# The last mixture of experts in an order by pairs of blocks

## The diff under test

Every engine now goes through the loop by pairs. TensorE does the two first-layer halves of pair p, the two second-layer halves of pair p - 1, the two groups of transposes of pair p, the scatter of pair p - 1 and, in two of the pairs, a gather. The matmul of the second bias stands ahead of the last scatter, as before. ScalarE and VectorE follow the same order. The operations and their number, the buffers and the semaphores stay.

```diff
+        steps = lambda p: [n for n in (2 * p, 2 * p + 1) if n < NCH]
 # scalar
-                for n in range(NCH + 4):
-                    if n >= 4 and n % 2 == 0:
-                        high((n - 4) // 2)
-                    if 1 <= n <= NCH:
-                        turned(n - 1)
-                    if n < NCH:
+                for p in range(NP):
+                    for n in steps(p):
                         act.wait_ge(h_biased, n + 1)
                         A.activation(h[n % 2][:], h[n % 2][:], ACT.Silu).then_inc(h_ready, 1)
+                    if p >= 1:
+                        high(p - 1)
+                    for n in steps(p):
+                        turned(n)
+                high(NP - 1)
 # vector
-                for n in range(NCH + 4):
-                    if n >= 4 and n % 2 == 0:
-                        low((n - 4) // 2)
-                    if n < NCH:
+                for p in range(NP):
+                    for n in steps(p):
                         biased(n)
-                    if n % 4 == 1 and n // 4 + 1 < NG:
-                        gathered(n // 4 + 1)
-                    if n % 4 == 2 and n // 4 + 2 < NG:
-                        gather_map(n // 4 + 2)
-                    if n % 2 == 1 and 1 <= n // 2 < NP:
-                        scatter_map(n // 2)
+                    if p >= 1:
+                        low(p - 1)
+                    if p % 2 == 0 and p // 2 + 1 < NG:
+                        gathered(p // 2 + 1)
+                    if p % 2 == 0 and p // 2 + 2 < NG:
+                        gather_map(p // 2 + 2)
+                    if p >= 1:
+                        scatter_map(p)
+                low(NP - 1)
 # tensor
-                for n in range(NCH + 4):
-                    if n < NCH:
+                for p in range(NP):
+                    for n in steps(p):
                         hidden(n)
-                    if 1 <= n <= NCH:
-                        turn(n - 1)
-                    if 2 <= n <= NCH + 1:
-                        output(n - 2)
-                    if n % 4 == 1 and n // 4 + 1 < NG:
-                        gather(n // 4 + 1)
-                    if n == NCH + 2:
-                        (the matmuls of the second bias)
-                    if n >= 4 and n % 2 == 0:
-                        scatter((n - 4) // 2)
+                    if p == 0:
+                        gather(1)
+                    else:
+                        for n in steps(p - 1):
+                            output(n)
+                    for n in steps(p):
+                        turn(n)
+                    if p >= 1:
+                        scatter(p - 1)
+                    if p >= 2 and p % 2 == 0 and p // 2 + 1 < NG:
+                        gather(p // 2 + 1)
+                for n in steps(NP - 1):
+                    output(n)
+                bias()
+                scatter(NP - 1)
```

More of the change, by code:

```diff
@@ L2646, in _, with bias @@
                 last.then_inc(row_psum, 1)
-                for n in range(NCH + 4):
-                    if n < NCH:
-                        hidden(n)
-                    if 1 <= n <= NCH:
-                        turn(n - 1)
-                    if 2 <= n <= NCH + 1:
-                        output(n - 2)
-                    if n % 4 == 1 and n // 4 + 1 < NG:
-                        gather(n // 4 + 1)
-                    if n == NCH + 2:
[L2657 to L2661, removed]
-                    if n >= 4 and n % 2 == 0:
-                        scatter((n - 4) // 2)
+                def bias():
+                    pe.wait_ge(mineT_ready, 1)
+                    pe.wait_ge(self.b_in, 16)
+                    for j in range(TT):
+                        t.matmul(acc(j), mineT[:, j * P:(j + 1) * P], self.b2[:], start=False, stop=False,
+                                 skip_group_check=True)
+                for p in range(NP):
+                    for n in steps(p):
+                        hidden(n)
+                    if p == 0:
[13 more added lines that the diff above has]
+                scatter(NP - 1)
 def attn1_ffn1(core, a, out):
```

## The computation

```python
def _L1_ffn_ref(x, Wg, bg, W1, b1, W2, b2):     # x: (8, 64, 256)
    D_MODEL, D_HIDDEN, NUM_EXPERTS = 256, 1024, 8
    gate_logits = jnp.einsum('btd,de->bte', x, Wg) + bg
    gate_scores = jax.nn.softmax(gate_logits, axis=-1)
    top1_idx = jnp.argmax(gate_scores, axis=-1)
    top1_mask = jax.nn.one_hot(top1_idx, NUM_EXPERTS, dtype=x.dtype)
    top1_weight = jnp.sum(gate_scores * top1_mask, axis=-1, keepdims=True)
    h = jax.nn.silu(jnp.einsum('btd,edh->bteh', x, W1) + b1)
    o = jnp.einsum('bteh,ehd->bted', h, W2) + b2
    return jnp.sum(o * top1_mask[..., None], axis=2) * top1_weight
...
x = x + _L1_ffn_ref(_layernorm(x, axis=-1), ...)
```

## Baseline

| | us |
|---|---|
| median of three runs (lowest, highest) | 1020.85 (1019.12, 1021.55) |
| the profiled execution, its own time | 1017.08 |
| its span in the profile | 1015.4 |
| TensorE matmuls busy in the span | 974.8 (96%) |
| loop of the last mixture, 928.85 to 1011 | about 82 |
| in 928.7 to 1013: TensorE, VectorE, ScalarE busy | 81.36, 23.82, 21.71 |
| granted TensorE clock in that stretch | 0.99 |

### One profiled run, no edit

One profiled execution on the slowest core, in us unless ns is written; L12 is line 12 of the kernel. 1 busy time (PEld: TensorE's weight loads), 2 busy tenths in 40 slices (PEclk: granted clock), 3 DMA queues, 4 the chain that ended last, 5 costly groups with the idle time before them and its releaser, 6 DMA issues. The chain is left out here.

```text
span 1015.4 us, 21154 instructions
## 1 busy us (share of the span) xinstructions
PE 974.8 (96%) x8844; PEld 806.2 (79%) x8844; DVE 557.7 (55%) x815; ACT 497.8 (49%) x716; POOL 168.3 (17%) x171
## 2 busy tenths in 40 slices
PE   8999999888799999899999999999999999989997
PEld 7888887756689985699999999999999987466554
DVE  5677777776434345655656564655555633285222
ACT  5777776363576636544454544445454431413221
POOL 2000000012134413102121111111111110320000
PEclk9999999999999999999999999999999999998999
DMA  5211110012122312111111111111130000899990
GB/s 165 74 47 47 47 49 3 19 46 65 42 64 92 93 72 95 42 43 42 43 42 41 41 41 41 41 41 41 41 124 0 1 1 11 279 341 285 292 293 21
DMA packets 55734, 81.42 MB, mean 80 GB/s; under 512 B 5217, under 2 KB 45106, under 8 KB 55666
## 3 DMA queue, kind: packets, MB, share of 16 engines
q1 hardware_dynamic: 55666, 80.43, 25.4%
HBM read 79.89 MB, written 0.52 MB: 79 GB/s over the span
## 5 line engine op out<-in xcount | busy, mean ns | idle before, releaser
L186 PE MATMUL ps<-f_pT_hi,f_cN_hi 128*128 128x256 f32 x512 | 145.4, 284 | 0.0
L186 PE MATMUL ps<-f_pT_hi,f_cN_lo 128*128 128x256 f32 x512 | 144.7, 283 | 0.0
L186 PE MATMUL ps<-f_pT_lo,f_cN_hi 128*128 128x256 f32 x512 | 144.7, 283 | 0.0
L1596 ACT ACTIVATE e_pr<-ps,e_negmax 128x1024 f32<-128x1024 f32 x64 | 71.5, 1118 | 129.9 <-DVE e_negmax L1601 127.6
L1867 DVE TENSOR_TENSOR f_pT_lo<-ps,f_pT_hi 128x1024 fp32r<-128x1024 f32 x64 | 78.3, 1224 | 82.0 <-ACT f_pT_hi L1805 82.0
L186 PE MATMUL ps<-e_cT_hi,e_qb_hi 128*128 128x512 f32 (+1 forms) x288 | 115.0, 399 | 0.0
L186 PE MATMUL ps<-e_cT_hi,e_qb_lo 128*128 128x512 f32 (+1 forms) x288 | 109.7, 381 | 0.0
L186 PE MATMUL ps<-e_cT_lo,e_qb_hi 128*128 128x512 f32 (+1 forms) x288 | 108.9, 378 | 0.0
L1805 ACT CAST f_pT_hi<-ps 128x1024 fp32r<-128x1024 f32 x64 | 65.1, 1017 | 84.7 <-PE ps L1917 84.6
L445 DVE SCALAR_TENSOR_TENSOR a_u<-ps,a_floor,a_cap 128x1024 f32<-128x1024 f32 x64 | 79.2, 1280 | 46.0 <-PE ps L540 45.6
L186 PEld LDWEIGHTS ps<-f_pT_hi,f_cN_hi 128*128 128x128 f32 x512 | 97.8, 191 | 2.6 <-issue 0.8
(11 more groups left out here) (388 smaller groups left out, 1993.2 us busy)
## 6 DMA issues: line engine op xcount, KB each, us to landing
k_w<-in_L_ffn_W SPq DMA_DIRECT2D x30, 1024.0 KB, 14.2
a_ctxT<-in_ctxT SPq DMA_DIRECT2D x16, 512.0 KB, 4.6
d_w<-in_L_ffn_w SPq DMA_DIRECT2D x32, 256.0 KB, 2.7
e_raw<-in_ctxT SPq DMA_DIRECT2D x8, 1024.0 KB, 5.0
e_raw<-in_ctx SPq DMA_DIRECT2D x8, 1024.0 KB, 5.4
k_b<-in_L_ffn_b SPq DMA_DIRECT2D x14, 256.0 KB, 12.3
e_wq<-in_L_xattn_w_q SPq DMA_DIRECT2D x1, 1024.0 KB, 5.1
e_wk<-in_L_xattn_w_k SPq DMA_DIRECT2D x1, 1024.0 KB, 7.7
```

Of the source, the lines that this page charges most:

```text
L186: last = nc.tensor.matmul(out, a[i], b[j], start=start and n == 0, stop=stop and n == 2, skip_group_check=skip)
L1596: nc.scalar.activation(pr[:, p % NPR, :], core.ps[p % 2][:], ACT.Exp, bias=negmax[:, p:p + 1], accum_out=total[:, p:p + 1]).then_inc(exp_r ...
```

## Expected

The prediction took TensorE to bound the kernel where the change acts: 2.8 to 3.9 us from fewer shape changes, plus 0.5, less 0.3, about 3.6 us saved, giving 1017.2 us, range 1014.9 to 1020.4.

## On the chip

New time over old: 0.9966, so close to no change.

| | before | after |
|---|---|---|
| median of 12 runs each, us | 1020.88 (1017.99 to 1025.93) | 1017.88 (1015.32 to 1018.65) |
| ratio after to before, 95% interval | | 0.9966 (0.9950 to 0.9982) |
| span of the profiled execution, us | 1015.4 | 1016.2 |
| start of the first first-layer matmul, us | 928.85 | 933.54 |
| start of the last scatter, us | 1009.87 | 1010.69 |

The kernel became 0.34% faster, about 3.5 us by the ratio. The two profiled spans don't show it. The loop is the place to read.

The account below looks back on a forecast made before the run.

Parts of the forecast that it names:

- TensorE bounds the loop, and no engine but it can pay: Loop of the last mixture: TensorE's groups run without idle time except 1.02 us; only fewer lost TensorE cycles help.
- A change of tile shape costs time, and 28 of them go: Between neighbouring TensorE groups: 45 changes of shape become 17, at 0.10 to 0.14 us each, worth 2.8 to 3.9 us.
- The wait near the end shrinks by 0.5 us: Ahead of the very last second-layer half: the last transposes, 0.5 us, fill part of TensorE's 1.02 us wait for the residue.
- The residue (the low part of a pair's sum, which the scatter reads) just fits, 0.3 us for all scatters: Every pair's scatter: residue ready after 0.86 us, behind about 1.1 us of transposes; 0.3 us loss allowed in all.
- First layers have two second-layer halves to cover bias and SiLU, and the weight reloads start no later: First layers in the loop: two second-layer halves cover bias and SiLU, weight reloads start no later; no size given.
- The sum: Whole change: 2.8 to 3.9 us, plus 0.5, less 0.3, about 3.6 us saved.
- The strongest way to a slower kernel: Last output, high copy, residue outlast two transpose groups: seven scatters wait 0.8 us each, 5.6 us, giving 1023 us; slower 0.07.
- Waits of the groups as the rival cause: A follow-up's rival: a group's price is its wait; 90 waits at 0.02 us or more add 2 us or more; no chance given.

## Afterwards

### Why the prediction was right, and which two sizes in it were wrong

The main cause: the order by pairs puts groups of the same tile shape side by side, and each change between 128*64 and 128*128 that it saves gives TensorE 0.16 us. Two kernels in the order by pairs, both with the scatters moved one pair later so that none waits, differed only in one group of transposes, which stood between the two second-layer halves in one of them. That one has four changes of shape in a pair (of those without a gather) and the other has two; they took 9.32 and 9.00 us for the pair, and 77.44 and 75.26 us for the loop, from the first first-layer matmul to the start of the last scatter. With transposes cut to tiles of 128*64, where both orders have two changes in such a pair, the order by halves took 9.94 us and the order by pairs 9.92: nothing was left of the gain.

The forecast of 1017.2 us came so close in part by luck: two of its sizes were wrong by about 1 us each, in opposite directions.

- **TensorE bounds the loop, and no engine but it can pay.** Right. The loop of the last mixture went from 81.02 to 77.15 us, and the whole kernel from 1020.88 to 1017.88 us, ratio 0.9966 (0.9950 to 0.9982). I had forecast 1017.2 us and 3.6 us less in the loop; it was 3.87 us.
- **A change of tile shape costs time, and 28 of them go.** The mechanism was right; its price of 0.10 to 0.14 us for each was too low. I had read 0.10 us as the difference of a second layer that hands over to a scatter and one that hands over to a first layer (1.87 and 1.77 us). That sees only the longer last step of the group that ends. The first step of the group that begins is longer too, and the 1.77 us had such a first step in it, as there were transposes ahead of it: with transposes cut to tiles of 128*64 it was 1.72 us. At 0.16 us the 28 changes are worth 4.5 us, not 2.8 to 3.9. The 0.16 us is a mean: 14 changes more, half of them into transposes and half out of them, gave it; two more around a scatter cost 0.18 us each, and with the scatters moved so that none waits, a pair with four fewer than in the kernel before took 9.00 us for 9.66, 0.165 us each.
- **The wait near the end shrinks by 0.5 us.** Right: the idle time that the profile names became 0.44 us from 1.02. Read from start to start, 0.68 us of wait was left there: the scatter started 1.09 us after the first of four transposes, and 0.41 us after it once it no longer needed the newest residue.
- **The residue (the low part of a pair's sum, which the scatter reads) just fits, 0.3 us for all scatters.** This term was mis-sized too: 1.4 us, nearly five times the 0.3. I had set the 0.86 us from the last second-layer matmul to the residue, and a little for the semaphore, against 1.1 us for two groups of transposes. But transposes that stand side by side and ahead of a scatter take 0.85 us and not 1.1: the 0.59 us of a group held parts of two changes of shape, and these go too. So the scatter waits 0.24 us in each of six pairs, 1.4 us. With each scatter one pair later the loop fell from 77.15 to 75.26 us: these waits and the 0.68 us of the last, 2.1 us, less about 0.2 us for the seams of the scatter that moved to the end.
- **First layers have two second-layer halves to cover bias and SiLU, and the weight reloads start no later.** The first half is right, as no first layer shows idle time. The reloads did start later: the last one of first-layer weights was issued 970.27 - 928.85 = 41.42 us into the loop before and 979.25 - 933.54 = 45.71 us into it after (42.93 us in a second kernel with the same order of groups, the one with more waits below). It cost nothing, since no first or second layer shows idle time.
- **The sum.** With the measured sizes it is 4.5 + 0.6 - 1.4 = 3.7 us, against 3.87 measured. The 0.2 us between them is within what the price of a change varied (0.16 to 0.18 us), and no run takes it apart. The strongest way to a slower kernel that I had named, a wait of 0.8 us in each scatter, was the right place to look, at over three times its size.
- **Waits of the groups as the rival cause.** Ruled out: with two more satisfied waits written at the head of each first layer, group of transposes and second layer, which made 45 instructions more in the profile, the loop took 77.15 us again.

What goes on at a change, the weight loads show in part. In the kernel after, TensorE and its weight loads where the second layer follows the first layer, same shape, and where the transposes follow the second layer, another shape:

```profile
952.40 0.14 PEld L2629 LDWEIGHTS ps<-k_w,k_hT 128*64 128x64 f32 x2 [0.29 <-issue]
952.83 3.62 PE L2629 MATMUL ps<-k_w,k_hT 128*64 128x256 f32 x32
...
956.38 0.86 PEld L2614 LDWEIGHTS ps<-ident,k_h 128*128 128x128 f32 x8 [0.38 <-issue]
956.38 1.09 PE L2614 MATMUL ps<-ident,k_h 128*128 128x128 f32 x8
```

From a first layer to a second layer the first weights of the next group load 952.83 - 952.40 = 0.43 us ahead of its first matmul, under the matmuls that still run. At the change the load has no lead. Elsewhere within one shape the lead is smaller (0.03 us from transposes to a scatter, 0.11 us from transposes of 128*64 to a second layer), and at the changes read it was 0.00 or 0.01 us. The Trainium skill, page "TensorEngine Tiling (Array Packing)", section "Key Properties", says that "Changing tiling mode (not just tile) drains the TensorE". The trace agrees in so far as a change between 128*64 and 128*128 costs 0.16 us here and the load ahead is gone. That the array drains no row shows by itself, and no run separates how much of the 0.16 us would be the drain and how much the load without its lead.

### What to carry to other kernels

Where TensorE shows no idle time but goes through groups of different tile shapes, count the changes of shape from group to group and put equal shapes side by side: 0.16 us each here, and satisfied waits cost nothing. Then measure again what hid behind the groups that moved together, for they get shorter by the same seams: here two groups of transposes, thought to take 1.1 us, took 0.85 us, and the scatter that needs the residue they were to hide started 0.24 us later than it could have. And read a group's cost from start to start; the same distance with four and with eight matmuls in it (1.09 and 1.10 us here) was a wait, though a row named only part of it.

### What the runs showed of the hardware that I had not expected

- A change of tile shape costs at both ends of the seam: a first layer ahead of transposes took 1.82 us with a change behind it and 1.72 us without, and a second layer 1.77 us with a change ahead of it and 1.72 us without (both without: transposes cut to tiles of 128*64).
- A wait of 0.24 us ahead of each scatter stood in no row as idle time of TensorE, since the modelled ends of the transposes (1.09 us from 967.52) reach up to the scatter's start. Where four transposes stood alone, 0.44 us of 0.68 was named.
- Turning fp32 tiles by plain matmuls with the identity, on tiles of 128*64, took twice the time of the transposes on 128*128: 16 instructions and 0.88 us for a group, where eight transposes side by side took 0.85 us, or 0.43 us for a group of four.
- The same code ahead of the mixture varied by 4.4 us between the two profiled executions, more than the effect of this change.
